# Segment sums in two passes of a graph network: the second pass spread over four engines, in groups of 512 rows

## What was changed

The groups become 512 rows (`GROUP_TILES = 4`), a unit has 4 groups, again 16 tiles, and the number of groups goes from 896 to 496 (units from 112 to 124). In the second pass DVE only compares, with the numbers 1 to 128 now in PSUM; ScalarE copies a unit's four results from PSUM to SBUF; GpSimd adds them to the sums. `sums_in` is cleared by GpSimd at the start of its part of the first pass. The clears of last groups and the first fill of `by_source` follow the group size.

```diff
+GROUP_TILES = 4
+GROUP = GROUP_TILES * TE
+NGROUP = NT * TE // GROUP + BUCKETS + 4
...
-                            sp.dma_start(by_source[bass.ds(row, GROUP), :].rearrange("(p k) f -> p k f", k=2),
-                                         zeros[:, :].unsqueeze(1).to_broadcast([128, 2, AW])).then_inc(loaded[0].sem, 16)
+                            sp.dma_start(by_source[bass.ds(row, GROUP), :].rearrange("(p k) f -> p k f", k=GROUP_TILES),
+                                         zeros[:, :].unsqueeze(1).to_broadcast([128, GROUP_TILES, AW])).then_inc(loaded[0].sem, 16)
...
             def _(pool):        # source_pass
+                nc.gpsimd.memset(sums_in[:, :, :], 0.0)
+                nc.gpsimd.iota(from_one[:, :], pattern=[[1, TE]], base=1, channel_multiplier=0,
+                               allow_small_or_imprecise_dtypes=True)
...
-        GU, RINGS = 8, 4        # source_sums
+        GU, RINGS, GTS = 4, 4, GROUP_TILES
...
-                nc.vector.memset(flat, 0.0)
-                nc.vector.tensor_scalar_add(from_one[:, :], iota_run[:, :], 1.0)
+                nc.vector.tensor_copy(numbers, from_one[:, :])
...
-                def add(n, parity):
-                    _, at = nc.values_load_multi_w_load_instructions(
-                        sum_at[0:1, bass.ds(n * GU, GU)], engines=(mybir.EngineType.DVE,), min_val=0,
-                        max_val=(BUCKETS - 1) * SUM_W)
-                    for g in range(GU):
-                        dve.wait_ge(sum_ready.sem, sum_ready.at(4 * n + g // 2 + 1))
-                        dve.sem_inc(pause.sem, 1)
-                        part = flat[:, bass.ds(at[g], SUM_W)]
-                        nc.vector.tensor_tensor(part, part, out_of(parity, g), ALU.add).then_inc(sum_read.sem, 1)
-                        dve.wait_ge(sum_read.sem, sum_read.at(GU * n + g + 1))
...
+            @block.scalar
+                    act.wait_ge(sum_ready.sem, sum_ready.at(n + 1))
+                    wait(act, added, GU * (n - 1))
+                    nc.scalar.activation(part[:, v % 2, :, :].rearrange("p (b g) f -> p b (g f)", g=2),
+                                         bank(2 * (v % 2), 2).rearrange("p (b f) -> p b f", b=2)[:, :, 0:2 * SUM_W], ACT.Copy
+                                         ).then_inc(sum_read.sem, 1)
...
+            @block.gpsimd
+                def add(n, parity):
+                    _, at = nc.values_load_multi_w_load_instructions(
+                        sum_at[0:1, bass.ds(n * GU, GU)], engines=(mybir.EngineType.Pool,), min_val=0,
+                        max_val=(BUCKETS - 1) * SUM_W)
+                    pool.wait_ge(sum_read.sem, sum_read.at(n + 1))
+                    pool.sem_inc(pause.sem, 1)
+                    for g in range(GU):
+                        here = flat[:, bass.ds(at[g], SUM_W)]
+                        nc.gpsimd.tensor_tensor(here, here, part[:, parity, g, :], ALU.add).then_inc(added.sem, 1)
+                        pool.wait_ge(added.sem, added.at(GU * n + g + 1))
+                        pool.sem_inc(pause.sem, 1)
```

More of the change, by code:

```diff
@@ L47 @@
 BUCKETS, DUMMY, TENS, PACK = 100, 98, 10, 8
-GROUP = 2 * TE
-NGROUP = NT * TE // GROUP + BUCKETS + 12
+GROUP_TILES = 4
+GROUP = GROUP_TILES * TE
+NGROUP = NT * TE // GROUP + BUCKETS + 4
 SUM_W = F + 2
@@ L224, in build @@
     same_ten = sb("same_ten", [PACK * TENS, TENS], at=bucket)
-    group_id = sb("group_id", [128, NGROUP // 128], at=bucket)
+    group_id = sb("group_id", [128, -(-NGROUP // 128)], at=bucket)
     last_rows_i = sb("last_rows_i", [1, 128], I32, at=bucket)
-    sum_at = sb("sum_at", [1, 128 * (NGROUP // 128)], I32, at=bucket)
+    sum_at = sb("sum_at", [1, 128 * (-(-NGROUP // 128))], I32, at=bucket)
     setup = ExitStack()
@@ L415, in _ @@
             pool.sem_inc(c["pool_setup"].sem, 1)
-            nc.gpsimd.iota(group_id[:, :], pattern=[[128, NGROUP // 128]], base=0, channel_multiplier=1,
+            nc.gpsimd.iota(group_id[:, :], pattern=[[128, -(-NGROUP // 128)]], base=0, channel_multiplier=1,
                            allow_small_or_imprecise_dtypes=True)
@@ L436, in _ @@
             never = NT * TE
-            span = (NGROUP * GROUP - never) // 128 * AW // 22
+            span = (NGROUP * GROUP - never) // 128 * AW // 44
             sp.dma_start(by_source[never:NGROUP * GROUP, :].rearrange("(p a) f -> p (a f)", p=128
-                                                                      ).rearrange("p (a b) -> p a b", a=22),
-                         blank[:, 0:span].unsqueeze(1).to_broadcast([128, 22, span])).then_inc(setup_dma.sem, 16)
+                                                                      ).rearrange("p (a b) -> p a b", a=44),
+                         blank[:, 0:span].unsqueeze(1).to_broadcast([128, 44, span])).then_inc(setup_dma.sem, 16)
             setup_dma.close(32)
@@ L781, in node_table @@
         source = x_in if messages else tab_in
-        NID = NGROUP // 128
+        NID = -(-NGROUP // 128)
         if messages:
@@ L789, in node_table @@
             last_row = sb("last_row", [128, BUCKETS], at=buf)
-            in_bucket = sb("in_bucket", [128, NGROUP // 128], at=buf)
+            in_bucket = sb("in_bucket", [128, -(-NGROUP // 128)], at=buf)
             is_before = sb("is_before", [128, NID, BUCKETS], at=buf)
@@ L1421, in edge_pass, with source_pass @@
         buf.close()
-    def source_pass():
+    def source_pass(sums_in, from_one):
         buf = ExitStack()
@@ L1620, in source_pass, with source_sums @@
         buf.close()
-    def source_sums(sums_in):
+    def source_sums(sums_in, from_one):
         buf = ExitStack()
-        GU, RINGS = 8, 4
+        GU, RINGS, GTS = 4, 4, GROUP_TILES
         LAPS = NGROUP // GU // RINGS
-        rows_in = sb("g_rows", [TE, RINGS, GU, 2 * AW], at=buf)
-        onehot = sb("g_onehot", [TE, RINGS, GU, 2, TE], at=buf)
-        from_one = sb("from_one", [TE, TE], at=buf)
+        rows_in = sb("g_rows", [TE, RINGS, GU, GTS * AW], at=buf)
+        onehot = sb("g_onehot", [TE, RINGS, GU, GTS, TE], at=buf)
+        part = sb("g_part", [TE, 2, GU, SUM_W], at=buf)
+        numbers, added = bank(7)[:, 0:TE], c["ea_turned"]
         flat = sums_in[:, :, :].rearrange("p w f -> p (w f)")
@@ L1632, in source_sums @@
         rows_loaded = nodes_in[0:RINGS]
-        group_rows = by_source.rearrange("(g p k) f -> p g (k f)", p=TE, k=2)
+        group_rows = by_source.rearrange("(g p k) f -> p g (k f)", p=TE, k=GTS)
         def out_of(n, g):
-            return bank(4 * n + g // 2)[:, (g % 2) * SUM_W:(g % 2 + 1) * SUM_W]
+            return bank(2 * n + g // 2)[:, (g % 2) * SUM_W:(g % 2 + 1) * SUM_W]
         with nc.Block() as block:
@@ L1648, in unit @@
                     n = RINGS * i + v
-                    wait(sp, sum_ready, 4 * (n - RINGS + 1))
+                    wait(sp, sum_ready, n - RINGS + 1)
                     sp.dma_start(rows_in[:, v, :, :], group_rows[:, bass.ds(n * GU, GU), :]).then_inc(rows_loaded[v].sem, 16)
@@ L1662, in compare @@
                     dve.wait_ge(rows_loaded[v].sem, rows_loaded[v].at(16 * (i + 1)))
-                    wait(dve, sum_ready, 4 * (n - RINGS + 1))
+                    wait(dve, sum_ready, n - RINGS + 1)
                     dve.sem_inc(pause.sem, 1)
-                    per_row = rows_in[:, v, :, :].rearrange("p g (k f) -> p (g k) f", k=2)[:, :, F:F + 1]
+                    per_row = rows_in[:, v, :, :].rearrange("p g (k f) -> p (g k) f", k=GTS)[:, :, F:F + 1]
                     nc.vector.tensor_tensor(onehot[:, v, :, :, :].rearrange("p g k e -> p (g k) e"),
-                                            from_one[:, :].unsqueeze(1).to_broadcast([TE, 2 * GU, TE]),
-                                            per_row.to_broadcast([TE, 2 * GU, TE]), ALU.is_equal).then_inc(hot_ready.sem, 1)
-                def add(n, parity):
-                    _, at = nc.values_load_multi_w_load_instructions(
-                        sum_at[0:1, bass.ds(n * GU, GU)], engines=(mybir.EngineType.DVE,), min_val=0,
-                        max_val=(BUCKETS - 1) * SUM_W)
-                    for g in range(GU):
-                        dve.wait_ge(sum_ready.sem, sum_ready.at(4 * n + g // 2 + 1))
-                        dve.sem_inc(pause.sem, 1)
-                        part = flat[:, bass.ds(at[g], SUM_W)]
-                        nc.vector.tensor_tensor(part, part, out_of(parity, g), ALU.add).then_inc(sum_read.sem, 1)
-                        dve.wait_ge(sum_read.sem, sum_read.at(GU * n + g + 1))
+                                            numbers.unsqueeze(1).to_broadcast([TE, GTS * GU, TE]),
+                                            per_row.to_broadcast([TE, GTS * GU, TE]), ALU.is_equal).then_inc(hot_ready.sem, 1)
                 for v in range(RINGS):
                     compare(0, v)
-                    if v:
-                        add(v - 1, (v - 1) % 2)
                 with dve.Fori(1, LAPS) as i:
@@ L1687, in _, with unit @@
                         compare(i, v)
```

(39 more changed lines are left out.)

## The program it belongs to

```python
msg  = gelu(_bn(node_repr[edges[1]]) @ W1 + b1)            # per edge, a function of dst alone
sums = segment_sum(msg, edges[0], num_segments=12500)      # by src, which is not sorted
cnt  = segment_sum(ones, edges[0], num_segments=12500)
agg  = sums / maximum(cnt, 1)
out  = gelu(_bn(concatenate([node_repr, agg])) @ W2 + b2)
...
x = _layernorm(x + _L0_gnn_ref(...))                       # then three more layers
```

## The kernel as it stood

| what | value |
|---|---|
| time, median of 3 | 12607.27 us (12605.4 to 12610.91) |
| time of the profiled execution | 12598.61 us, span 12596.8 us |
| busy PE / DVE / ACT / POOL | 6511.8 / 5344.6 / 2944.2 / 8200.3 us |
| first fill of `by_run` and `by_source`, 6.3 and 14.8 MB | 65 to 125 us, 400 to 427 GB/s |
| clears of last groups (SyncE's queue issues them) | 319.99 to 421.40 us |
| GpSimd's scatters of the messages to `by_run` | end at 430.2 us; next block at 440 us |
| GpSimd's wait for the first rows of the first pass | 12.2 us |
| first pass | 440 to 2466 us |
| second pass, with its memset | 2466.8 to 3381.8 us |
| DMA in 2478 to 2488 us, the second pass's first loads | 306 GB/s, share 0.95 |
| granted clock of TensorE, 2500 to 2940 us | 0.83 |
| GpSimd memset of 128 x 1664 f32 | 1.47 us |

### One profiled run, no edit

How to read it: one execution, slowest core, us unless ns; L and a number is a source line. 1 busy time by engine, 2 the same in 40 slices (tenths; PEclk the granted TensorE clock), 3 DMA queues, 4 the chain that set the end, 5 groups by cost and what they waited for, 6 DMA issues and landing times. The chain is left out here.

```text
span 12596.8 us, 149997 instructions
## 1 busy us (share of the span) xinstructions
PE 6511.8 (52%) x33516; PEld 4985.5 (40%) x33516; DVE 5344.6 (42%) x17611; ACT 2944.2 (23%) x5385; POOL 8200.3 (65%) x8603
## 2 busy tenths in 40 slices
PE   1466666566679999974333333333333323333333
PEld 1244444355555555544333333333333323333332
DVE  6355555555556656553222222222222333343335
ACT  5222222200154444442111111111111112221223
POOL 3777777600047777766777776777777657777773
PEclk6788888788889999986555555555555556666665
DMA  4533333344434444443333333333333433333333
GB/s 160 129 105 104 104 105 105 104 136 136 119 103 134 131 132 134 134 135 109 102 106 105 102 106 117 99 105 102 105 105 102 134 66 117 117 114 117 117 115 84
DMA packets 1176009, 1435.40 MB, mean 114 GB/s; under 512 B 408171, under 2 KB 982801, under 8 KB 1125728
## 3 DMA queue, kind: packets, MB, share of 16 engines
q1 hardware_dynamic: 894288, 854.82, 21.4%
q0 software_dynamic: 274944, 575.97, 15.8%
q10 hardware_dynamic: 6672, 3.41, 0.1%
HBM read 805.39 MB, written 628.09 MB: 114 GB/s over the span
## 5 line engine op out<-in xcount | busy, mean ns | idle before, releaser
L1344 POOL DMA_INDIRECT E_got<-table,E_idx x3136 | 2983.9, 952 | 1021.7 <-issue 955.0
L1379 PE MATMUL ps<-E_got,E_onehot 128*128 128x128 f32 x6272 | 1462.8, 427 | 2504.0 <-DMA E_got<-table,E_idx 2504.0
L1873 POOL DMA_INDIRECT m_got<-table,idx x1568 | 1482.0, 945 | 1630.4 <-DVE idx L1964 1155.7
L1379 PEld LDWEIGHTS ps<-E_got,E_onehot 128*128 128x128 f32 x6272 | 1357.7, 328 | 2609.1 <-issue 2609.1
L1608 POOL DMA_INDIRECT by_source<-to_send,pos_i x1568 | 1528.0, 975 | 490.1 <-issue 450.4
L2212 POOL DMA_INDIRECT a_got<-table,a_idx x1568 | 1483.5, 946 | 534.1 <-issue 477.4
L1355 DVE COPY E_idx<-src_T 128x8 int32 (+1 forms) x392 | 75.3, 192 | 3008.0 <-PE ps L1379 3000.7
L1401 ACT ACTIVATE E_sums<-ps 128x512 f32<-128x512 f32 x784 | 468.1, 597 | 3506.9 <-PE ps L1379 3506.9
L2299 PE MATMUL ps<-a_msg,a_onehot 128*128 128x136 f32 x3136 | 631.2, 378 | 353.4 <-DVE a_msg L2264 299.7
L1700 PE MATMUL ps<-g_rows,g_onehot 128*128 128x130 f32 x3584 | 552.0, 326 | 381.6 <-DVE g_onehot L1666 381.6
L2299 PEld LDWEIGHTS ps<-a_msg,a_onehot 128*128 128x128 f32 x3136 | 580.7, 275 | 401.7 <-issue 323.5
(11 more groups left out here) (428 smaller groups left out, 12487.1 us busy)
## 6 DMA issues: line engine op xcount, KB each, us to landing
runs<-E_sums SPq DMA_DIRECT2D x196, 1024.0 KB
g_rows<-by_source SPq DMA_DIRECT2D x112, 1056.0 KB
runs<-a_sums SPq DMA_DIRECT2D x98, 1088.0 KB
rows_in<-by_run SPq DMA_DIRECT2D x1568, 64.0 KB
runs<-m_sums SPq DMA_DIRECT2D x98, 1024.0 KB
E_got<-table,E_idx POOLq DMA_INDIRECT x3136
ea<-edge_attr SPq DMA_DIRECT2D x97, 512.0 KB
by_source<-to_send,pos_i POOLq DMA_INDIRECT x1568
```

The lines of the kernel that those rows point to most:

```text
L1344: nc.gpsimd.indirect_dma_start(got[:, v, t, :], None, tab_in, bass.IndirectOffsetOnAxis(ap=idx4[:, v, t:t + 1], axis=0)).then_inc(gathered ...
L1379: ins = nc.tensor.matmul(bank(2 * v + t // 4)[:, (t % 4) * F:(t % 4 + 1) * F], onehot[:, v, t, :], got[:, v, t, :], start=True, stop=True)
L1873: nc.gpsimd.indirect_dma_start(got[:, v, t, :], None, tab_in, bass.IndirectOffsetOnAxis(ap=idx4[:, v, t:t + 1], axis=0)).then_inc(gathered ...
```

## A guess before measuring

The prediction took GpSimd's serial chain of address load and additions to bound the second pass. Its terms, 12607 - 283 (second pass) + 47 (clears), gave 12371 us; it predicted 12375 us, range 12250 to 12510.

## Measured

The kernel now needs 2.4% less time.

The kernel takes 12309.04 us (median of 4, 12299.52 to 12311.23) against 12606.33 us (12600.58 to 12610.91): ratio 0.9762, 95% interval 0.975 to 0.9774, 297 us less. The profiled execution has a span of 12297.8 us, 299.0 us under the span of before.

The account below looks back on a forecast made before the run.

Parts of the forecast that it names:

- the main mechanism: Second pass: a GpSimd chain of one address load and four additions a unit, each waiting for the one before, 5.0 us.
- The term of the second pass: Second pass: 5.0 us a unit, 620 us, and some 12 us of start, 632 us: 283 us less than before.
- TensorE's floor: Second pass: TensorE needs at least about 3.9 us a unit; if it set 4 us, the kernel is near 12250 us.
- their 47 us: Before the first pass: doubled clears take 154 us for 101, end after the scatters, and add about 47 us.
- the larger first fill should hide under the search: Before the first pass: the larger first fill runs beside the search and adds no time.
- it should fit into the 12 us that GpSimd waits for its first rows: First pass: the 10.9 us memset, moved to GpSimd, fits into its 12 us wait.
- The way to slower: Second pass: the comparison shuts GpSimd out of SBUF 2.3 us a unit; 7.3 us a unit, 12656 us; slower 0.05 overall.
- the 12371 us of the sum: Whole kernel: 12607 us, less 283 in the second pass, plus 47 for the clears.

## Afterwards

### Why the prediction was right, and where a step was wrong

The prediction was 12375 us (12250 to 12510), faster with a chance of 0.93; 12309.04 us was measured, 297 us less than before, where 232 had been forecast. The direction and the range held, and so did the main mechanism, a chain of half as many additions and address reads on GpSimd that still paces the pass. Several steps did not.

**The main cause.** The second pass went from 915.0 to 556.1 us because groups of 512 rows need 496 additions and address reads where groups of 256 need 896. That chain paced the pass, on whichever engine it lay. With the larger groups and DVE adding as before the change, the pass took 570.7 us and the kernel 12312.64 us. With comparisons, copies and additions spread over the engines but groups of 256, the pass took 940.2 us and the kernel 12634.88 us, slower than before. About 310 of the 359 us are the halved chain (an estimate: 344 us without the spread, less 11 us for the memset that left the pass and 25 us for a shorter period of the additions). The spread itself is worth 15 us of the pass, and in the kernel's time it does not stand out (12309.04 us, 12299.52 to 12311.23, against 12312.64 us, 12310.76 to 12316.6).

**The term of the second pass was mis-sized.** The prediction put the new chain on GpSimd, rightly, and estimated 5.0 us a unit: 2.0 us for four addresses and four additions every 0.75 us, 632 us in all. Measured were 4.37 us a unit and 556.1 us: an address read takes 1.77 us, counted from the last addition's end to the next one's start, and additions follow each other every 0.66 to 0.72 us. Four additions of 0.44 us, three gaps of 0.25 us and one address read make the 4.3 us of most units. This is the largest error, 76 us.

**TensorE's floor was mis-sized, and its bound never reached.** The prediction gave 3.9 us a unit. With GpSimd's address reads taken out TensorE was busy 400.00 of 400 us at 3.57 us a unit, and the pass took 457.4 us. In the changed kernel GpSimd keeps it from that: TensorE was busy 437.5 of 500 us.

**The share of the larger groups was not priced.** The prediction's own figures would have given it: half the additions on DVE, and an address read of 2.0 us that fits under the 2.29 us comparison. It priced only both parts together, and so could not say that the spread over engines brings next to nothing.

**The clears were sized right, and their 47 us came out partly by luck.** Forecast were 154 us of clears, ending after GpSimd's scatters, and 47 us on the path; measured were 151 us and a first pass that begins 46.6 us later. But 8.8 of these 46.6 us are the clears' later start, which the forecast put at nothing (next step). From their old start at 319.99 us, clears of 154 us end at 474 us; the first pass began 7.2 us after their end, which makes 481 us and 41 us on the path. The rate behind the 154 us (27 MB at 175 GB/s) is that of the bursts, while the clears before the change moved half as much in 101 us, pauses included. It held because the pauses nearly vanished, for which no reason had been given.

**The first fill did not stay hidden.** The step that failed is "the larger first fill should hide under the search". The fill nearly doubled, to 27.5 MB; the search's gathers ran beside it for longer, DVE waited for them for 14.0 and not 6.8 us, the last of them started 8.6 us later, and the clears began 8.8 us later. They began late in all six kernels with groups of 512 rows measured here (327.2 to 329.2 us), and at 320.5 us in the kernel with groups of 256 rows and the work spread.

**What limits the clears.** It is the size of the pieces: read from a zero tile of whole 2112-byte rows, not of 528-byte ones, the same bytes took 113 us, the first pass began 38 us earlier, and the kernel took 12268.37 us.

**The memset was not free.** The step that failed is "it should fit into the 12 us that GpSimd waits for its first rows". GpSimd's time did have room, but while it cleared 128 x 13000 values, two DVE copies of 128 x 8 values took 10.9 us each and not 0.17, and the first scatter came 10.3 us later in its block. The first pass as a whole was 6.2 us longer than before the change. With the memset back on DVE it was as short as before (2026.0 us), the second pass was 11.2 us longer, and the kernel took the same time, 12309.67 us in one run. The Trainium skill, "SBUF — State Buffer", section "Who interferes with whom", says that copies of DVE can take a port that GpSimd also needs, and that one then waits for the whole instruction of the other; the trace agrees, 10.92 us of copy beside 10.93 us of memset.

**The way to slower was named, and the change avoids it.** The prediction's worst case was that the comparison shuts GpSimd out in every unit, 7.3 us a unit. With the numbers of the comparison in SBUF the contention is there, and costs 88 us (12396.99 us in one run, 5.14 us a unit), as most of a comparison falls into GpSimd's reading of addresses. The change keeps the numbers in PSUM, and its additions stay at 0.41 to 0.46 us. Without that, the spread over the engines (pass 650.3 us) would be worse than DVE doing both (570.7 us).

The terms add up: against the forecast the second pass is 76 us shorter, the first pass 6 us longer and all that follows 7 us longer, which makes 63 of the 62 us by which the 12371 us of the sum missed 12309 us. The late start of the clears is in none of these, since the first pass begins where the forecast had it.

### What to carry to other kernels

When a serial chain of small operations paces a stage, count its links before moving it: halving the links took the unit from 8.00 to 4.51 us on the same engine, while moving the chain to another engine took off 0.14 us more, and with all the links cost time. Work that moves to an engine with idle time is not free for that alone: here a 10.93 us memset on GpSimd held two small copies of DVE for 10.92 and 10.85 us. So look for neighbours whose durations suddenly equal the moved instruction's. And ask what a larger unit does to the padding and clearing that it needs, everywhere: here 47 us came back on the path. Larger pieces recover 38 of them, and the other 9 are a first fill that no longer hid. And when a forecast term comes out to the microsecond, check its start and its length apart.

### What the runs showed of the hardware

- DVE copies of 128 x 8 values lasted 10.92 and 10.85 us beside a GpSimd memset of 10.93 us, and 0.24 and 0.18 us without it.
- A GpSimd addition of 128 x 130 took 1.10 us beside a comparison of DVE with both inputs in SBUF, and 0.41 to 0.46 us beside the same comparison with one input in PSUM; the comparison took 2.29 us either way.
- The same addition takes 0.29 us on DVE (one input in PSUM) and 0.44 us on GpSimd. The Trainium skill, "GPSIMD Engine Reference", section "3.1 Elementwise — side-by-side cycle accounting", has a ratio of 1.96 for additions of 2048 values; at 130 the trace has 1.5. Reading four addresses holds GpSimd up for 1.77 us and eight for 2.9 us.
- Gathers beside a first fill at 400 GB/s and more made DVE wait: 14.0 us in all beside 27.5 MB of it, 6.8 us beside 14.8 MB.
- Writes to HBM ran at about 225 GB/s in pieces of 528 bytes and at about 355 GB/s in pieces of 2112, scatters of GpSimd included, both at a full DMA share.
- TensorE's granted clock was 0.83 of full (between the levels of 1.2 and 2.4 GHz) in the second pass of before, where TensorE stood idle for 381.6 us beside 552.0 us busy. It was 1.00, the upper level, in that of the changed kernel (95.0 us idle, 472.4 busy) and of the one without address reads (28.8 and 445.8).
